# Opening loads of X in halves, score products in fp32, and a fifth phase that adds into stored sums by accumulating transfers

### Which function is being tuned?

```python
# x (32, 128, 2048), cond_128 (32, 128); all fp32
def cond(x, embedding, W0, b0, W1, b1, W2, b2, weight, bias_k):
    h = gelu(embedding @ W0 + b0); h = gelu(h @ W1 + b1)
    att = softmax(h @ W2 + b2)                              # (32, 8)
    agg_w = einsum('bk,koi->boi', att, weight[..., 0])      # a 128x128 matrix for each b
    agg_b = att @ bias_k
    return einsum('boi,bih->boh', agg_w, x) + agg_b[:, :, None]

def ffn(input, weight, bias, centroids, assignments):       # weight 2048x2048, centroids 64x2048
    x = input.reshape(-1, 2048)
    hits = softmax(x @ centroids.T / 0.1) > 0.01
    query_sel = any(hits, axis=1); cluster_sel = any(hits, axis=0)
    dense = x @ weight.T + bias
    out = where(query_sel[:, None] & cluster_sel[assignments][None, :], dense, 0)
    return out.reshape(4, 1024, 2048)

out = x + ffn(cond(x, ...), ...)
```

### What does the change do?

Three things are changed. At the beginning X's first two units are loaded, summed and split in halves of 512 columns, not in five pieces; W's first tile is loaded and split whole; and nine products on ones, ahead of the first product of X, are dropped. The scores' two small steps use fp32 operands (one product each) in place of high and low fp32r parts; the VectorE operations that made the low parts and added the two halves of the scores go. In the fifth phase ScalarE copies each product to a buffer, and two transfers from GpSimd's queue add it to `k` and to `n` in memory, where before each sum was loaded, added to on VectorE and stored.

```diff
-    [("add", "k", "k"), ("add", "n", "n")],
+    [("onto", None, ("k", "n"))],
...
-FIRST_X = [(0, 0, 2), (0, 2, 4), (1, 0, 4), (0, 4, 8), (1, 4, 8)]
-FIRST_X_SUM_AT = {1: 3, 5: 4}
-FIRST_X_SPLIT_AT = {3: 3, 7: 4}
-
-WARM = 9
+FIRST_X = [(0, 0), (1, 0), (0, 1), (1, 1)]
+FIRST_X_SUM_AT = {1: (0, 1), 5: (1, 1)}
+FIRST_X_SPLIT_AT = {3: (0, 1), 7: (1, 1)}
...
+def kept_count(n):
+
+    return n + 1 if n < EARLY else EARLY + n - UNITS * 4 + 1
...
+        def last_store(of, n):
+
+            return next((UNITS * ph + n % UNITS, j) for ph in reversed(range(n // UNITS))
+                        for j, use in enumerate(USES[ph]) if use[2] == of or use[0] == "onto" and of in use[2])
...
+            def load_first_x(n, h):
+
                 for which, (group, half) in enumerate(X_BLOCKS[0]):
                     slot = x_index(n, which)
-                    signal = x_in[slot] if end == KH else x_first_in[i][which]
-                    sp.dma_start(x_raw[:, slot, first * P:end * P], xT[group, half, n, :, first * P:end * P]).then_inc(signal, 16)
...
+                    signal = x_in[slot] if h else x_first_in[slot]
+                    sp.dma_start(x_raw[:, slot, BANKS[h]], xT[group, half, n, :, BANKS[h]]).then_inc(signal, 16)
...
-            load_first_w(0)
-            load_first_x(0)
-            load_first_w(1)
-            load_first_x(1)
+            load_first_x(0, 0)
+            load_w(0, 0)
             load_w(0, 1)
+            load_first_x(1, 0)
             load_w(0, 2)
-            load_first_x(2)
             load_w(0, 3)
-            load_first_x(3)
+            load_first_x(0, 1)
             sp.dma_start(packed[:, :], small_in).then_inc(small_in_done, 16)
             load_w(0, 4)
-            load_first_x(4)
+            load_first_x(1, 1)
...
+                    if how == "onto":
+                        pool.wait_ge(kept, kept_count(n))
+                        for name in to:
+
+                            m, j = last_store(name, n)
+                            pool.wait_ge(c_out[PLAN[m, j][0]], 16 * PLAN[m, j][2])
+                            nc.gpsimd.dma_start(partial[name][n % UNITS, :, :], c_buf[:, slot, :],
+                                                accum_op=ALU.add).then_inc(c_out[slot], 16)
+                        continue
...
-                if stores > 1:
+                if n >= EARLY:
+                    m, j = before
+                    if USES[m // UNITS][j][0] == "done":
+                        act.wait_ge(z_lo_ready, place(m) + 1)
+                    else:
+                        act.wait_ge(c_out[slot], 16 * PLAN[m, j][2])
+                elif stores > 1:
                     act.wait_ge(c_out[slot], 16 * (stores - 1))
                 nc.scalar.copy(two(c_buf[:, slot, :]), z_of(n)[:, :, :]).then_inc(kept, 1)
...
-                nc.scalar.copy(dt_hi[:, :], dots_ps).then_inc(dt_hi_ready, 1)
...
+                nc.scalar.copy(dots[:, :], dots_ps).then_inc(dots_ready, 1)
...
-                nc.scalar.copy(xc[:, :, 0, :], xc_ps).then_inc(xc_hi_ready, 1)
+                nc.scalar.copy(xc[:, :, :], xc_ps).then_inc(xc_ready, 1)
...
                 for i in range(2):
                     nc.vector.scalar_tensor_tensor(out=scores[:, i, :], in0=c_rowsum[:, :], scalar=agg_b[:, b + i:b + i + 1],
-                                                   in1=sc_ps[:, i, 0:NC], op0=ALU.mult,
-                                                   op1=ALU.add).then_inc(scores_begun, 1)
-                dve.wait_ge(scores_begun, 2 * pair + 2)
-                nc.vector.tensor_tensor(scores[:, :, :], scores[:, :, :], sc_ps[:, :, NC:2 * NC],
-                                        ALU.add).then_inc(scores_ready, 1)
...
+                                                   in1=sc_ps[:, i, :], op0=ALU.mult,
+                                                   op1=ALU.add).then_inc(scores_ready, 1)
...
                 for i in range(2):
-                    for part in (dt_hi, dt_lo):
-                        last = nc.tensor.matmul(xc_ps[:, i, :], part[:, i * P:(i + 1) * P], stacked_r[:, :],
-                                                start=(part is dt_hi), stop=(part is dt_lo))
+                    last = nc.tensor.matmul(xc_ps[:, i, :], dots[:, i * P:(i + 1) * P], stacked[:, :], start=True, stop=True)
...
-                    nc.tensor.matmul(sc_ps[:, i, :], agg[:, slot, 0, :], xc[:, i, :, :].rearrange("p a c -> p (a c)"),
-                                     start=True, stop=False)
-                    last = nc.tensor.matmul(sc_ps[:, i, 0:NC], agg[:, slot, 1, :], xc[:, i, 0, :], start=False, stop=True)
+                    last = nc.tensor.matmul(sc_ps[:, i, :], agg_w[:, slot, :], xc[:, i, :], start=True, stop=True)
...
-            pe.wait_ge(ones_ready, 1)
-            for _ in range(WARM):
-                nc.tensor.matmul(z_of(2)[:, 0, 0:P], ones[:, :], ones[:, :], start=True, stop=True)
```

More of the change, by code:

```diff
@@ L192, in x_count @@
 def x_count(n):
-    return n + 4
+    return n + 3
 def x_sums(n):
-    return n + 4 if n < EARLY else n + 4 - EARLY
-def w_count(ph, kt):
-    return KH * ph + kt + 2
+    return n + 3 if n < EARLY else n + 3 - EARLY
 def w_sums(ph, kt):
@@ L226, in c_plan @@
             loads[slot] += of is not None
-            stores[slot] += to is not None
+            stores[slot] += 0 if to is None else 2 if how == "onto" else 1
             plan[n, i] = (slot, loads[slot], stores[slot], before)
@@ L325, in adaln_ffn_kernel @@
         att_diag = sb_early("att_diag", [B, B * K], F32)
-        dt_hi = sb_early("dt_hi", [P, 2 * P], F32R)
-        dt_lo = sb_early("dt_lo", [P, 2 * P], F32R)
-        xc = sb_early("xc", [P, 2, 2, NC], F32R)
+        dots = sb_early("dots", [P, 2 * P], F32)
+        xc = sb_early("xc", [P, 2, NC], F32)
         stacked = sb_early("stacked", [P, NC], F32)
-        stacked_r = sb_early("stacked_r", [P, NC], F32R)
         c_sum = sb_early("c_sum", [P, NC], F32)
@@ L372, in adaln_ffn_kernel @@
         rowsum_dram = nc.dram_tensor("rowsum_all", [ROWS // 2, P], F32, kind="Internal").ap()
-        x_first_in = [[sem(f"x_first_in{i}_{which}") for which in range(2)] for i in range(3)]
-        w_first_in = sem("w_first_in")
+        x_first_in = [sem(f"x_first_in{i}") for i in range(4)]
         x_in = [sem(f"x_in{i}") for i in range(X_RING)]
@@ L503, in stored @@
         def stored(n, i):
-            return sum(1 for m, j in PLAN if m >= EARLY and (m, j) <= (n, i) and USES[m // UNITS][j][2] is not None)
+            return sum(1 for m, j in PLAN if (m, j) <= (n, i) and USES[m // UNITS][j][0] == "sub")
+        def last_store(of, n):
+            return next((UNITS * ph + n % UNITS, j) for ph in reversed(range(n // UNITS))
+                        for j, use in enumerate(USES[ph]) if use[2] == of or use[0] == "onto" and of in use[2])
         def wait_z_free(engine, who):
@@ L518, in wait_z_free @@
                 uses = USES[before // UNITS]
-                if uses[-1][0] == "keep":
-                    engine.wait_ge(kept, before + 1)
+                if uses[-1][0] in ("keep", "onto"):
+                    engine.wait_ge(kept, kept_count(before))
                 elif uses[-1][0] == "done":
@@ L605, in wait_raw_free @@
                 else:
-                    sp.wait_ge(w_lo_ready, w_count(before[0], before[1]))
+                    sp.wait_ge(w_lo_ready, KH * before[0] + before[1] + 1)
             def load_w(ph, kt):
@@ L631, in load_partials @@
                             sp.wait_ge(c_out[slot], 16 * PLAN[m, j][2])
-                    m, j = next((UNITS * ph + n % UNITS, j) for ph in reversed(range(n // UNITS))
-                                for j, use in enumerate(USES[ph]) if use[2] == of)
+                    m, j = last_store(of, n)
                     sp.wait_ge(c_out[PLAN[m, j][0]], 16 * PLAN[m, j][2])
@@ L789, in split_x, with split_first_x @@
                 nc.scalar.copy(x_hi[:, n % S_RING, :], x_of(n)).then_inc(x_hi_ready, 1)
[L791 to L798, removed]
+            def split_first_x(n, h):
+                act.wait_ge(x_summed, FIRST_X.index((n, h)) + 1)
+                nc.scalar.copy(x_hi[:, n, BANKS[h]], x_of(n)[:, BANKS[h]]).then_inc(x_hi_ready, 1)
             def split_w(ph, kt):
@@ L840, in split_dots_x @@
                 if pair == 0:
-                    act.wait_ge(x_summed, 3)
+                    act.wait_ge(x_summed, 2)
                 if i >= 2:
@@ L847, in split_dots_x, with copy_dots @@
                 nc.scalar.copy(to, of.rearrange("p b (k t) -> p b k t", k=CHUNK)).then_inc(dx_hi_ready, 1)
-            def split_dots(pair):
+            def copy_dots(pair):
                 act.wait_ge(dx_used, 4 * pair + 4)
@@ L852, in split_dots, with copy_xc @@
                     act.wait_ge(xc_made, pair)
-                nc.scalar.copy(dt_hi[:, :], dots_ps).then_inc(dt_hi_ready, 1)
-            def split_xc(pair):
+                nc.scalar.copy(dots[:, :], dots_ps).then_inc(dots_ready, 1)
```

(83 more changed lines are left out.)

38 lines of the change are left out of this document (12 added, 26 removed).

### What did one profiled run look like?

One profiled execution on the slowest core, in us unless ns is written; L12 is line 12 of the kernel. 1 busy time (PEld: TensorE's weight loads), 2 busy tenths in 40 slices (PEclk: granted clock), 3 DMA queues, 4 the chain that ended last, 5 costly groups with the idle time before them and its releaser, 6 DMA issues.

```text
span 1414.4 us, 16858 instructions
## 1 busy us (share of the span) xinstructions
PE 1402.8 (99%) x6465; PEld 1165.4 (82%) x6465; DVE 1090.7 (77%) x1157; ACT 395.6 (28%) x504; POOL 86.7 (6%) x171
## 2 busy tenths in 40 slices
PE   8999999999999999999999999999999999999998
PEld 6888888888888788888888887888888888888887
DVE  5777769767766978988978987455678899897777
ACT  4445635554433212222111130111211122211111
POOL 0000000000000000000100001010000000000000
PEclk9999999999999999999999999999999999999999
DMA  8346744675447788987989987899977886777542
GB/s 287 141 173 246 287 190 143 224 260 193 172 144 261 287 293 317 342 321 272 328 288 345 370 317 287 303 336 392 366 276 253 296 318 214 285 260 281 205 143 77
DMA packets 113456, 370.92 MB, mean 262 GB/s; under 512 B 12624, under 2 KB 25824, under 8 KB 113376
## 3 DMA queue, kind: packets, MB, share of 16 engines
q1 hardware_dynamic: 90480, 286.47, 56.8%
q0 software_dynamic: 22896, 83.37, 15.4%
HBM read 281.70 MB, written 88.09 MB: 261 GB/s over the span
## 4 chain that ended last, share of the span: by engine, by line
PE 91%; DVE 4%; DMA 2%; issue 1%; ACT 1%; SPq 0%; DVEq 0%; ACTq 0%
PE z_ps L1390 80%; PE e_ps L1339 6%; PE e_ps L1298 4%; DMA x_raw<-in_xT 1%; DMA w_raw<-in_w_rows 0%; DMA w_raw<-in_w 0%; DVE dx_lo L1081 0%; PE e_ps L1315 0%; DVE agg_w L1138 0%; DVE w_lo L972 0%; DVE z_lo L993 0%; DVE c_raw L1134 0%; DVE c_buf L982 0%; DVE temp L1020 0%; DVE temp L1012 0%
## 5 line engine op out<-in xcount | busy, mean ns | idle before, releaser
L1390 PE MATMUL z_ps<-w_hi,x_hi 128*128 128x512 f32 (+1 forms) x1800 | 561.3, 392 | 2.6 <-ACT w_hi L808 1.2
L1390 PE MATMUL z_ps<-w_lo,x_hi 128*128 128x512 f32 (+1 forms) x1800 | 557.6, 390 | 1.2 <-DVE w_lo L953 0.7
L1390 PE MATMUL z_ps<-w_hi,x_lo 128*128 128x512 f32 (+1 forms) x1800 | 556.3, 389 | 0.0
L1390 PEld LDWEIGHTS z_ps<-w_lo,x_hi 128*128 128x128 f32 x1800 | 338.5, 188 | 74.1 <-DVE w_lo L953 1.6
L1390 PEld LDWEIGHTS z_ps<-w_hi,x_lo 128*128 128x128 f32 x1800 | 338.9, 188 | 71.0
L1390 PEld LDWEIGHTS z_ps<-w_hi,x_hi 128*128 128x128 f32 x1800 | 332.1, 188 | 69.2 <-issue 3.3
L789 ACT CAST x_hi<-x_raw 128x1024 fp32r<-128x1024 f32 x80 | 84.3, 1054 | 617.9 <-PE z_ps L1390 592.5
L984 DVE TENSOR_TENSOR c_buf<-c_buf,z_ps 128x1024 f32<-128x1024 f32 x95 | 114.4, 1218 | 86.0 <-PE z_ps L1390 80.5
L1012 DVE TENSOR_TENSOR temp<-temp,e_ps 128x1024 f32<-128x1024 f32 x63 | 76.8, 1219 | 77.0 <-PE e_ps L1339 76.7
L960 DVE TENSOR_TENSOR x_lo<-x_raw,x_hi 128x1024 fp32r<-128x1024 f32 x80 | 97.6, 1219 | 4.2 <-ACT x_hi L789 4.2
L1081 DVE TENSOR_TENSOR dx_lo<-x_raw,dx_hi 128x1024 fp32r<-128x1024 f32 x64 | 78.1, 1220 | 24.3 <-ACT dx_hi L847 24.1
(11 more groups left out here) (127 smaller groups left out, 953.6 us busy)
## 6 DMA issues: line engine op xcount, KB each, us to landing
x_raw<-in_xT SPq DMA_DIRECT2D x188, 512.0 KB, 6.7
w_raw<-in_w SPq DMA_DIRECT2D x77, 512.0 KB, 6.2
c_buf<-partial_m SPq DMA_DIRECT2D x64, 512.0 KB, 5.2
fin<-in_x SPq DMA_DIRECT2D x64, 512.0 KB, 5.3
out<-fin POOLq DMA_DIRECT2D x63, 512.0 KB, 4.9
partial_m<-c_buf POOLq DMA_DIRECT2D x32, 512.0 KB, 3.2
w_raw<-in_w_rows SPq DMA_DIRECT2D x32, 512.0 KB, 6.9
partial_n<-c_buf POOLq DMA_DIRECT2D x32, 512.0 KB, 6.9
```

Of the source, the lines that this page charges most:

```text
L1390: last = nc.tensor.matmul(piece_z(c) if n == LAST else z_of(n)[:, c, :], xt[:, s, kt * P:(kt + 1) * P], wt[:, j % W_RING, cols], start=(kt ...
```

### How long did it take before?

| | before |
|---|---|
| median of three runs | 1416.57 us |
| the profiled execution's own time | 1416.17 us |
| its span in the profile | 1414.4 us |
| TensorE busy | 1402.8 us (99%) |
| VectorE busy | 1090.7 us (77%) |
| ScalarE busy | 395.6 us (28%) |
| GpSimd busy | 86.7 us (6%) |
| moved by DMA | 370.92 MB, mean 262 GB/s |
| waits for others in TensorE's table of waits | 8.2 us |

### What was expected?

The prediction took TensorE to bound the kernel and summed 1416.6 us - 1 (scores' products) - 1 (wait for the dots' low part) + 1.5 (beginning), the fifth phase adding nothing, to about 1416 us, range 1411 to 1427 us.

### Faster or slower?

Run time stayed within half a per cent, down by 0.23%.

| | before | after |
|---|---|---|
| median of eight runs each | 1415.24 us | 1411.21 us |
| lowest and highest | 1413.63 to 1418.0 | 1410.48 to 1413.72 |
| the profiled execution's own time | 1416.17 us | 1411.83 us |
| its span in the profile | 1414.4 us | 1410.0 us |
| TensorE busy | 1402.8 us | 1395.5 us |

The ratio on record, after over before, is 0.9977, with a 95% interval of 0.9968 to 0.9986: faster by 3.3 us, or 2.0 to 4.5 us by the interval. The medians of the table lie 4.0 us apart, 0.28%. By either the change is inside 0.3%.

The account below looks back on a forecast made before the run.

Parts of the forecast that it names:

- The sum: Whole kernel: 1416.6 - 1 - 1 + 1.5, about 1416 us, from the scores' saving, the gone wait and the beginning.
- TensorE bounds the kernel: Whole kernel: TensorE is the limit, busy 200.18 of 201 us in the fifth phase's stretch; its named waits total about 8 us.
- Fifth phase: 842 to 1043 us: VectorE loses 32 additions, SyncE 32 loads; this shortens nothing, and the DMA share stays near 0.92.
- the danger that was named: Fifth phase: slow accumulating transfers stall copies and delay X; 32 accumulations losing 1 us each end near 1448 us; slower 0.24.
- step of 12.5 us: Fifth phase: each step takes 12.5 us and uses one buffer of the ring.
- a ring of four: Fifth phase: four copy buffers, one used per step, leave some 37 us for a pair of accumulating transfers.
- 16 us to land, as estimated: Fifth phase: an accumulating 512 KB transfer takes twice the plain store's 8 us or so, and still fits.
- Scores: Small score products: fp32 saves about 2.5 us at most, counted as 1; a 1.2 us wait for `dt_lo` may go, counted as 1.
- The estimated saving of 0.08 us: Scores: two fp32 products take 0.28 us against 0.36 us for four, 32 times; about 2.5 us at most, counted as 1.
- Beginning: Opening: the first product starts near 8.8 rather than 6.13 us, but the old opening lost its lead; counted as +1.5 us.
- I count +1.5: Opening: net loss of 1.5 us entered in the sum for the later start, less the old opening's lost lead.
- the old opening's lost lead: Opening before: TensorE stood idle before 14.75 us, then ran pairs at 0.85 us, against 0.46 us after 20 us.

### Why was the prediction right, and which step was not?

The forecast was no change that matters, 1416 us in a range of 1411 to 1427. The kernel went from 1415.24 to 1411.21 us by the medians; the ratio on record says 0.23% faster (0.14 to 0.32%), which is 3.3 us. The main cause is the opening: with halves of X, a whole first tile of W and the new order of loads, TensorE starts 2.8 us later and then runs without a stop, and reaches a common milestone, the product for `h1`, at 20.7 us instead of 24.0 us in the profiled pair. Timed alone, the changed opening took 1412.57 us against 1414.38 us (ratio 0.9990, 0.1 to 2.7 us less). A smaller part, 0.8 to 1.4 us in the traces, is the one wait for the low part of the centroid dots, which the fp32 scores take away. The fifth phase contributes nothing that the runs can tell.

The result lies only 0.2 us above the low end of the range, and that it lies inside is luck in part. The sum forecast 0.5 us less than before and named no way in which the opening could gain. It also started from 1416.6 us, a median of three runs, where eight runs gave 1415.24 us: 1.3 us of the miss of 4.8 us is that.

**TensorE bounds the kernel: right.** It is busy 99% of the span before and after, the 36 us less of work that VectorE has in the fifth phase bought nothing, and only idle time and a slow clock of TensorE were to be had. The prediction named only the first 20 us as idle; the last 184 us have 4.0 us of it too, and the last 180 us after have 4.4, which the change leaves alone.

**Fifth phase, nothing gained and nothing lost: right.** With the accumulating transfers alone the kernel took 1414.25 us against 1414.38 us; with the whole change less these transfers the ratio to the kernel before was 0.9977, as with them. The DMA share stayed at 0.91, and the danger that was named, copies that stall and X that comes late, did not come: X's loads took 9.7 us to land where they had taken 8.1 us, but ScalarE's copies waited for no transfer and TensorE for no load there. The prediction's step of 12.5 us was too long, since the 201 us read for the phase hold more than its 16 steps: with the whole change the transfers of one sum were issued at 903.86 and 914.74 us, 10.9 us apart, so a ring of four leaves about 33 us and not 37. Nor did an accumulating transfer take 16 us to land, as estimated: with these transfers alone the medians were 6.7 and 9.9 us, against 7.6 and 8.3 us for the plain stores. What doubled was the DMA engines' time: GpSimd's queue went from 23.5% to 51.2% of their time for the same 17.83 MB, while SyncE's fell from 69.3% to 40.6% with 17.8 MB of loads less. The Trainium skill, page "DMA: Bandwidth & Descriptors", section "SDMA does more than copy", says that each DMA engine has small compute units inline with its data stream, an elementwise add among them. The traces agree as far as they go: VectorE lost the additions, and the DMA engines' time for the same bytes doubled. Whether the addition or the reading of the stored sum takes that time is not shown.

**Scores: the wait right, the saving wrong.** One 1.2 us wait was forecast to go, and did: with the fp32 scores alone the stretch from the first dots to the row-sum product shrank from 337.4 to 336.2 us, and it measured 336.2 us in all four kernels with fp32 scores, 337.0 to 337.6 us in the others. The timing can't tell so small a part: 1413.81 us against 1414.38 us, ratio 0.9996 (0.9988 to 1.0005). The estimated saving of 0.08 us for each of the small steps was nought: two fp32 products of 64 columns hold TensorE for 0.37 us, the four low and high ones for 0.36 us. The sum doubled the 0.14 us that one fp32 product holds TensorE, and two in a row measured more than twice that. Why is not shown. The pair behind takes 0.54 to 0.55 us instead of 0.455 us in both forms, so it isn't the difference.

**Beginning, the step that failed: "I count +1.5".** The start was foreseen well (near 8.8 us; 8.97 us measured), and so was the old opening's lost lead, but the sum charged the later start and gave too little credit for what follows. The profile before could have priced it: after the first product of X TensorE stood idle for 2.9 us in four spells, and slow pairs, most of them at the half clock, cost it about 5.5 us. After the change these were nothing and 2.2 us. So the term was -3.3 us in the profiled pair and -1.4 us in the timed runs of the opening alone, and not +1.5.

That pair flatters the change, though. The old opening reached the milestone at 24.0 us in the kernel before, at 22.2 us with the fp32 scores alone and at 21.8 us with the transfers alone, all with the same opening; the new one at 20.7 us with the whole change, 21.2 us alone and 21.3 us with the scores but without the transfers. The means, 22.7 and 21.1 us, differ by 1.6 us, and the timed run with the opening alone says 1.4 us (0.1 to 2.7). With the 0.8 to 1.4 us of the wait that is 2.4 to 3.0 us; the whole change measured 3.3 us by its ratio (2.0 to 4.5), and 3.3 us without the fifth phase too. Opening and scores timed alone, 1.4 and 0.6 us by their ratios, add up to less, within their intervals; whether they help each other stays open.

**What in the opening does it: shown in part.** Each profile's milestone splits into the start of the first product of X, 9.5 us for 21 pairs at full speed, the idle spells that the profile names behind the start, and what slow pairs cost (the remainder), all in us:

| opening, and what else is changed | start | idle | slow pairs | milestone |
|---|---|---|---|---|
| old, kernel before | 6.1 | 2.9 | 5.5 | 24.0 |
| old, fp32 scores alone | 6.2 | 2.5 | 4.0 | 22.2 |
| old, transfers alone | 6.1 | 2.2 | 4.1 | 21.8 |
| old, with one load moved | 6.1 | 1.1 | 6.4 | 23.1 |
| new, whole change | 9.0 | 0 | 2.2 | 20.7 |
| new, alone | 8.6 | 0 | 3.1 | 21.2 |
| new, with the scores, without the transfers | 9.3 | 0 | 2.5 | 21.3 |
| the same, products on ones put back | 7.5 | 0.5 | 2.4 | 20.0 |

Every profile of the new opening has less of both losses than any of the old one, and the two weigh about the same in the means (2.2 against 0.1 us idle, 5.0 against 2.5 us in slow pairs), against a start that is about 2.5 us later. What brings this about is known in part. The nine products on ones have no part in it that shows: put back, they left 1411.01 us against 1411.09 us without them. The order of loads is not settled: with X's second unit loaded ahead of W's third tile in the old opening, the gap before that tile's products was 0.21 us, against 0.43 to 1.18 us with the old order, but the clock came late and the time, 1413.17 us against 1414.38 us, is not clear of noise. The size of the pieces was not tried by itself.

The clock stays the looser part. With the old opening it reached full speed for good at about 19.5 us in the profiled kernel before, after it had risen once and fallen back, and at 15.5 and 12.9 us with the scores and with the transfers alone; with the new one at about 13, 14.6 and 13 us. So the old opening can have as early a clock as the new one. That unbroken work brings the full clock early would fit the new opening, but the kernel with the one load moved stands against it: there TensorE paused for only 0.21 us between 8.07 and 18.5 us, and the clock stayed at half until the end of that. The Trainium skill, page "TensorE: Matmul & The Clock Gate", section "What's actually happening", says that the half clock is the default, that activity releases it, and that the point of the change varies since what watches the activity doesn't start with the kernel. The traces agree that the point varies: with the new opening it came 3.6 to 6.0 us behind the first product of X. The old opening's rises for good lie 6.6 us apart, the new one's 1.8 us, and the kernel before had lost a full clock that it already had.

### What carries over to other kernels?

In an opening that waits for its loads, don't price the first start alone: take a milestone that both programs share, and count from there back the late start, the idle spells and the pairs at half clock. A start that is 2.8 us later and never stops beat an early one with four gaps and slower pairs. And where profiled executions of the same opening differ by 2 us, one pair of profiles tells the direction of such a term, not its size; when TensorE is 99% busy, 36 us less on VectorE bought nothing, and what the 50 us in all are worth is the one wait that they happened to cause.

### What was not expected of the hardware?

- With the sums added in memory, GpSimd's queue of 512 KB transfers held the DMA engines 2.2 times as long as with plain stores of the same bytes (51.2% against 23.5% for 17.83 MB), yet the median landing moved only from 7.6 and 8.3 us to 6.7 and 9.9 us.
- TensorE's clock fell back to half after gaps of 1.18 and 0.47 us: pairs were at full speed at 12.94 us and 0.85 us apart from 16.64 us to 19.2 us, 2.6 us or more of the slow pace in the midst of dense work. With the transfers alone the gaps at that place were 0.84 and 0.47 us, and the clock did not fall. These rows give no rule for when it does.
- The clock column must be read with the rows beside it: in the kernel after it reads 1.00 for the first 20 us, while the pairs from 8.97 us to 12.87 us are 0.85 us or more apart, the half level. The spacing of equal products showed it, the column didn't. Nor does the column sort the timed runs: of 53 runs of the kernel before that were timed beside the experiments, the 36 with a mean granted clock of 0.997 or less took 1414.6 us in the mean and the 17 others 1414.4 us.
